# Two-layer graph network on one core: six instead of four tiles of gathered rows made by matmul per iteration of layer 0's last loop, keyed by the source's lower ten bits

## The chip, the cores and the metric

The kernel runs on one core of a Trainium2 chip. Its engines are TensorE (matmul, PE), VectorE (DVE), ScalarE (ACT), GpSimd (POOL) and SyncE (SP), each with its own queue of instructions, and they wait for each other on semaphores. The metric is the device time of one execution in microseconds.

## The reference, cut to what matters

12,500 nodes with 32 features and 212,500 edges sorted by destination. Two layers, each on a layer norm with ReLU of the features:

```python
h = jnp.maximum(_layernorm(x), 0.0)
# layer 0
msgs = (h * norm_src[:, None])[src]
agg = jax.ops.segment_sum(msgs, dst, num_segments=n) * norm_dst[:, None]
x = x + jax.nn.relu(agg @ weight + bias)
h = jnp.maximum(_layernorm(x), 0.0)
# layer 1: messages from h[src], edge features through an MLP, and edge_sh; segment_sum over dst
x = x + _L1_gnn_ref(h, ...)
```

`norm_src` and `norm_dst` are the inverse roots of the nodes' out and in degrees. What matters here is `[src]`: for each edge the row of its source node is fetched.

## The kernel before, in words

Nodes are padded to 12,800 (`NODES`), edges to 208 chunks of 1,024, a chunk being 8 tiles of 128 edges. A chunk's rows lie in one of four slots of `g` (`RING = 4`), one row an edge on 128 partitions.

Layer 0 has these stages. First the degrees are counted, while GpSimd already gathers raw rows of `x` for the 28 "early" chunks; VectorE sets the pace. Then `table1`, the normed features, is written to DRAM. In the "beside" loop (14 iterations) regular and early chunks alternate. In the "alone" loop (31 iterations of four chunks, j = 0 to 3) only regular chunks are left. Layer 1 follows (52 iterations) with gathers from `table2`.

A tile of rows gets into `g` in one of two ways. GpSimd gathers it: one indirect DMA a tile (line 431), in the order of chunks and tiles, once the chunk's indices have landed and its slot is free, which VectorE signals by making the one-hots of a later chunk (`onehot1_ready`). Or it is *made*, in the alone loop alone, for the last tile of each chunk (`MADE = 7`): the table is held in SBUF as three bf16 parts (`split`) in 7 groups of 128 keys with 16 nodes a key; a node's key is its number over 16. VectorE computes the edges' keys (line 958) and compares them with each group's key numbers (line 962, two groups an instruction; `source`), TensorE multiplies (line 644, 7 groups x 3 parts, 512 columns) and gets the key's 16 rows for each edge, VectorE takes the right one by the lower four bits (lines 971 and 977) into `g`. `source` and the PSUM bank are double buffers. `whole` (lines 372 and 374) is the load of the table that `split` is made from; it is issued on SyncE behind the table's store, and the loop's index loads are queued behind it.

In the alone loop the order of code is the order of work on each engine. For chunk j VectorE makes the next chunk's one-hots (line 909), then `next_rows`: the comparison for the tile after next and the choice of the next chunk's tile; then it waits for this chunk's segment sums and adds them to `acc_a` (line 921). At j = 1 (`LOOK`) it finishes a block of 512 nodes if its sums are complete: copy (line 1081), matmul on TensorE (line 676), layer norm, store to `table2`. TensorE runs the next tile's 21 matmuls, waits for this chunk's gathers and made tile, and sums by one-hot matmuls (line 610), which also need VectorE to have added the chunk before.

Of the kernel before, what the change touches and what calls it, by code (L numbers as in the profile page):

```python
# [68 lines left out]
GROUP = 16  # L69
GROUP_LOG = GROUP.bit_length() - 1  # L70
GROUPS = -(-NODES // (P * GROUP))
MADE = TILES - 1
M_ALL = RING * (REG_ITERS - A_ITERS)


def gnn_program(nc, x_rows, src_all, src_chunks, src_rows, dst_all, dst_chunks, edge_t, sh_chunks,
                w_l0, b_l0, w1, b1, w2, skip_w, sel_a, sel_b, ident_in, out):
    assert EARLY % RING == 0 and REG_ITERS > A_ITERS + 1
    assert BLOCKS % TABLE_PARTS == 0
    assert CHUNKS % (2 * HB // TILES) == 0 and CHUNKS % 2 == 0  # L80
    with ExitStack() as ctx:
# [41 lines left out]
        low = sb("low", [P, CHUNKS])  # L123
# [30 lines left out]
        keys = flat_b[:, 0:RING * P].bitcast(I32).rearrange("p (j e) -> p j e", e=P)  # L154
# [22 lines left out]
        low_i = acc_a[:, 5 * T_ALL:5 * T_ALL + CHUNKS].bitcast(I32)  # L177
# [114 lines left out]
        def taken(alone):  # L292
            return TILES - 1 if alone else TILES

        def landed1(i, alone):

            first_table = GATH * EARLY_ITERS
            if alone:
                return 16 * taken(True) * i + (first_table + GATH * A_ITERS - 16 * taken(True) * (A_ITERS - 1))
            return GATH * i + (first_table + GATH)  # L300

        def landed2(i):
            return GATH * i + (landed1(REG_ITERS - 1, True) + GATH)

        def number(i, j):

            return RING * i + (j - RING * A_ITERS)
# [6 lines left out]
        def _(sp):  # L314
# [25 lines left out]
            def load_key(c, j):  # L340

                row = src_rows[c:c + 1, MADE * P:] if isinstance(c, int) else src_rows[bass.ds(c, 1), MADE * P:]
                sp.dma_start(keys[:, j, :], row.to_broadcast([P, P])).then_inc(keys_in[j], 16)

            def load1(i, alone):
                for j in range(RING):

                    sp.wait_ge(gathered[j], landed1(i, alone))
                    sp.dma_start(idx[:, j, :], load_from(src_chunks, RING * i + (EARLY + RING + j))).then_inc(idx_in[j], 16)
                    if alone:  # L350
                        sp.wait_ge(key_ready, number(i, j) + 1)
                        load_key(RING * i + (EARLY + RING + j), j)
# [14 lines left out]
            for k in range(2):  # L367
# [3 lines left out]
            full = GROUPS - 1  # L371
            sp.dma_start(whole[:, 0:full, :], table1[0:full * P * GROUP, :].rearrange(
                "(k p b) f -> p k (b f)", p=P, b=GROUP)).then_inc(whole_in, 16)
            sp.dma_start(whole[0:(NODES - full * P * GROUP) // GROUP, full, :], table1[full * P * GROUP:, :].rearrange(
                "(p b) f -> p (b f)", b=GROUP)).then_inc(whole_in, 16)
# [8 lines left out]
            for j in range(RING):  # L384
                sp.wait_ge(gathered[j], landed1(REG_ITERS - 1, True))
                sp.dma_start(idx[:, j, :], src_chunks[j]).then_inc(idx_in[j], 16)
                sp.dma_start(sh[:, j, :, :], sh_chunks[j].rearrange("p (t d) -> p t d", d=4)).then_inc(sh_in[j], 16)
# [10 lines left out]
            with sp.Fori(0, ITERS - 1) as i:  # L398
                final = final_blocks(sp, RING * i + (LOOK - 1))
                for j in range(RING):  # L400
                    c = RING * i + j

                    sp.wait_ge(hidden_psum, 2 * c + 2)
                    sp.dma_start(ef[32 * j:32 * j + 32, :], load_from(edge_t, c + RING)).then_inc(ef_in[j], 16)
                    sp.wait_ge(gathered[j], landed2(i))
# [11 lines left out]
        def _(pool):  # L417
# [5 lines left out]
            def gather(i, table, iteration, free, tiles=TILES):  # L423

                for j in range(RING):
# [4 lines left out]
                    for t in range(tiles):  # L430
# [29 lines left out]
            gather(A_ITERS - 1, table1, A_ITERS + EARLY_ITERS, beside(A_ITERS - 1), taken(True))  # L460
            with pool.Fori(0, REG_ITERS - A_ITERS - 1) as i:
                gather(i, table1, i + (EARLY_ITERS + 1 + A_ITERS), alone(i), taken(True))
# [9 lines left out]
        def _(act):  # L472
# [76 lines left out]
            def coefs(i, j):  # L549
# [4 lines left out]
                act.wait_ge(gathered[j], landed2(i))  # L554
# [26 lines left out]
        def _(pe):  # L581
# [54 lines left out]
            def source_rows(m, b):  # L636

                if isinstance(m, int) and m >= M_ALL:
                    return
                pe.wait_ge(source_ready, m + 1)  # L640
                wait(pe, row_made, m - 1)
                for k in range(GROUPS):
                    for n in range(3):
                        mm = pe.matmul(ps[:, R_BANK + b, :], source[:, b, k, :], split[n][:, k, :],  # L644
# [3 lines left out]
            def beside_early(i):  # L648
                for pos, (is_early, k) in enumerate(UNITS):
# [4 lines left out]
                    else:  # L654
                        if UNITS[(pos + 1) % len(UNITS)][0]:
                            early_norms(2 * i + UNITS[pos + 1][1])
                        pe.wait_ge(gathered[k], landed1(i, False))
# [28 lines left out]
            source_rows(0, 0)  # L686
# [87 lines left out]
        def _(dve):  # L774
# [55 lines left out]
            for iota, m in ((iota_p, P), (iota_r, NR)):  # L830
# [13 lines left out]
            link(dve.tensor_scalar(low_i, src_i.rearrange("p (c t) -> p c t", t=TILES)[:, :, MADE],  # L844
                                   GROUP - 1, None, ALU.bitwise_and))
# [34 lines left out]
            dve.memset(whole[:, GROUPS - 1, :], 0.0).then_inc(whole_clear, 1)  # L880
# [71 lines left out]
            def make_source(m, j, b, load):  # L952

                if isinstance(m, int) and m >= M_ALL:
                    return
                dve.wait_ge(keys_in[j], 16 * (load + 1))
                wait(dve, source_ready, m)
                dve.tensor_scalar(key, keys[:, j, :], GROUP_LOG, None, ALU.logical_shift_right).then_inc(key_ready, 1)
                dve.wait_ge(key_ready, m + 1)
                for k in range(0, GROUPS, 2):  # L960
                    n = min(2, GROUPS - k)
                    ins = dve.tensor_tensor(source[:, b, k:k + n, :], key[:, None, :].to_broadcast([P, n, P]),  # L962
# [3 lines left out]
            def choose(m, c, j, b):  # L966

                if isinstance(m, int) and m >= M_ALL:
# [4 lines left out]
                    in0=iota_all[:, 0:GROUP, None].to_broadcast([P, GROUP, FEAT]), scalar=low[:, bass.ds(c, 1)],  # L973
                    in1=ps[:, R_BANK + b, :].rearrange("p (b f) -> p b f", f=FEAT),
                    op0=ALU.is_equal, op1=ALU.mult).then_inc(chosen_ready, 1)
                dve.wait_ge(chosen_ready, m + 1)
                dve.tensor_reduce(g[:, j, MADE, 0:FEAT], chosen, AX, ALU.add).then_inc(row_made, 1)

            def next_rows(i, j):

                m = number(i, j)
                i1, j1 = i + (j + 1) // RING, (j + 1) % RING
                i2, j2 = i + (j + 2) // RING, (j + 2) % RING
                make_source(m + 2, j2, j % 2, i2 - A_ITERS)
                choose(m + 1, RING * i1 + (EARLY + j1), j1, (j + 1) % 2)
# [65 lines left out]
            def alone(i):  # L1051
                for j in range(RING):
                    if not (isinstance(i, int) and j == RING - 1):
                        make_onehot(RING * i + (EARLY + j + 1), 1 - j % 2, onehot1_ready)
                    next_rows(i, j)
# [54 lines left out]
            dve.wait_ge(whole_in, 32)  # L1110
# [5 lines left out]
            choose(0, RING * A_ITERS + EARLY, 0, 0)  # L1116
            make_source(1, 1, 1, 0)
# [189 lines left out]
```

## Time and profile before

| | us |
|---|---|
| median of 3 runs | 4201.06 (4196.9 to 4211.59) |
| profiled execution | 4201.77 |
| its span | 4199.9 |
| alone stage (892 to 2020) | 1128 |
| busy: TensorE, VectorE, GpSimd | 3350.6, 2865.8, 3145.1 |

The time is the execution's; the span goes from its first to its last instruction, and 1.87 us lie around it. Busy time counts instructions at work. GpSimd's gap of 0.3 us between two gathers is shown as idle by "issue". Timelines give the start, the duration, and in brackets the idle time before with what ended it.

### The profile page before, as it was taken

The numbers are of one execution on the slowest core, as the hardware profiler recorded it, in microseconds if no ns is written. First come the engines' busy times: TensorE is split into PE (matmuls) and PEld (weight loads), VectorE is DVE, ScalarE is ACT, GpSimd is POOL, SyncE is SP. The second block draws the span as 40 slices with busy tenths as digits, with TensorE's granted clock in tenths as the row PEclk, the third lists the DMA queues.
The fourth block names the chain that finished last, engine by engine and source line by source line (L and its number), as shares of the span: only waits on it lengthen the run. The fifth ranks groups of instructions, "written<-read, shape, count | busy, mean of one in ns | idle before, by whom it ended". The sixth has DMA issues, their size and how long they took to land.

```text
span 4199.9 us, 74403 instructions
## 1 busy us (share of the span) xinstructions
PE 3350.6 (80%) x19469; PEld 2278.1 (54%) x19563; DVE 2865.8 (68%) x6134; ACT 745.9 (18%) x2424; POOL 3145.1 (75%) x3210
## 2 busy tenths in 40 slices
PE   4654444447877787777799999999999999999998
PEld 3543444434444443343466666666666666666666
DVE  9995444446666665555587777777777777777776
ACT  0000000010000000000433333333333333333332
POOL 7767777777777777777677777777777777777775
PEclk9998555558888888888899999999999999999998
DMA  2012111111111111111111111111111111111111
GB/s 54 14 32 56 38 38 38 38 27 21 23 23 22 23 23 22 21 22 21 25 29 29 28 28 28 30 28 28 28 28 29 28 28 28 30 28 28 28 29 18
DMA packets 238296, 119.48 MB, mean 28 GB/s; under 512 B 148880, under 2 KB 226065, under 8 KB 238161
## 3 DMA queue, kind: packets, MB, share of 16 engines
q0 software_dynamic: 102528, 52.70, 8.7%
q1 hardware_dynamic: 124969, 48.99, 5.2%
q10 hardware_dynamic: 10768, 17.44, 1.3%
q8 instruction: 12, 0.20, 0.0%
q14 instruction: 19, 0.16, 0.0%
HBM read 113.94 MB, written 4.92 MB: 28 GB/s over the span
## 4 chain that ended last, share of the span: by engine, by line
POOL 65%; issue 25%; DVE 6%; PE 1%; DVEq 1%; DMA 1%; POOLq 1%; ACT 0%; SPq 0%; ACTq 0%
POOL g L431 65%; DVE acc_b L858 4%; DVEq L858 0%; DMA g<-table,idx 0%; PE ps L610 0%; PE ps L644 0%; DMA x<-x_rows 0%; PE ps L676 0%; POOLq L429 0%; POOLq L247 0%; DMA table<-hn 0%; DVEq L865 0%; DVE xc L816 0%; DVE stat L818 0%; DVE stat L814 0%
## 5 line engine op out<-in xcount | busy, mean ns | idle before, releaser
L431 POOL DMA_INDIRECT g<-table,idx x2980 | 2925.1, 982 | 956.8 <-issue 902.8
L729 PE MATMUL ps<-w_s,hid 128*128 128x256 f32 x3328 | 887.5, 413 | 53.3 <-DVE prod_a L1162 46.0
L729 PEld LDWEIGHTS ps<-w_s,hid 128*128 128x128 f32 x3328 | 638.5, 202 | 496.4 <-issue 347.8
L644 PE MATMUL ps<-split_s,prod_a 128*128 128x512 bf16 x1674 | 578.8, 429 | 82.1 <-DVE prod_a L962 66.5
L1167 DVE TENSOR_REDUCE msg_b<-prod_b 128x128 f32<-128x1024 f32 x416 | 503.1, 1209 | 0.0
L558 ACT ACTIVATE q<-g,sh 128x32 f32<-128x32 f32 x1664 | 375.3, 308 | 666.7 <-DMA g<-table,idx 666.5
L717 PE MATMUL ps<-ef,w_s 32*64 32x512 f32 x832 | 471.9, 648 | 6.5 <-issue 6.4
L610 PE MATMUL ps<-onehot,g 128*33 128x68 f32 x2880 | 269.5, 263 | 254.1 <-issue 183.2
L610 PEld LDWEIGHTS ps<-onehot,prod_a 128*128 128x128 f32 x3328 | 398.3, 193 | 90.2 <-issue 84.1
L610 PE MATMUL ps<-onehot,prod_a 128*128 128x68 f32 x3328 | 405.9, 276 | 48.4 <-issue 43.2
L921 DVE TENSOR_TENSOR acc_a<-acc_a,ps 33x68 f32 (+1 forms) x416 | 90.4, 217 | 507.3 <-PE ps L610 412.9
L546 ACT ACTIVATE hid<-ps,b_s 64x512 f32<-64x512 f32 x416 | 281.2, 676 | 777.8 <-PE ps L717 777.6
L1152 DVE TENSOR_TENSOR prod_b<-ps,q 128x768 f32<-128x768 f32 x416 | 394.9, 949 | 23.7 <-issue 13.6
L610 PEld LDWEIGHTS ps<-onehot,g 128*33 128x33 f32 x2880 | 233.6, 137 | 323.8 <-issue 298.0
L1135 DVE TENSOR_TENSOR vsh<-g,sh 128x192 f32<-128x192 f32 x208 | 81.7, 393 | 469.4 <-ACT q L561 462.9
L644 PE MATMUL ps<-xc,prod_a 128*128 128x512 bf16 x837 | 346.2, 414 | 0.0
L909 DVE TENSOR_TENSOR onehot<-iota_all,dst_rel 128x544 f32<-128x544 f32 x416 | 299.1, 719 | 63.3 <-issue 55.1
L644 PEld LDWEIGHTS ps<-split_s,prod_a 128*128 128x128 bf16 x1736 | 175.3, 107 | 305.8 <-issue 106.7
L1162 DVE TENSOR_TENSOR prod_a<-ps,q 128x512 f32<-128x512 f32 x416 | 283.5, 682 | 0.0
L431 POOL DMA_INDIRECT g<-x_rows,idx x224 | 219.5, 980 | 70.1 <-issue 67.7
L593 PE MATMUL ps<-acc_b 128*128 128x100 bf16 x1664 | 172.7, 273 | 122.3 <-DVE acc_b L858 122.3
L610 PE MATMUL ps<-onehot,msg_b 128*56 128x68 f32 x3328 | 241.0, 226 | 0.0
(127 smaller groups left out, 2792.0 us busy)
## 6 DMA issues: line engine op xcount, KB each, us to landing
g<-table,idx POOLq DMA_INDIRECT x2980
ef<-edge_t SPq DMA_DIRECT2D x208, 128.0 KB
ef<-src_rows ACTq DMA_DIRECT2D x27, 512.0 KB, 3.6
prod_b<-src_rows SPq DMA_DIRECT2D x124, 64.0 KB, 2.9
idx<-src_chunks SPq DMA_DIRECT2D x416, 4.0 KB
g<-x_rows,idx POOLq DMA_INDIRECT x224
sh<-sh_chunks SPq DMA_DIRECT2D x208, 16.0 KB, 1.6
table<-hn ACTq DMA_DIRECT2D x5, 320.0 KB, 3.5
```

What stands on the lines that cost most here:

```text
L431: pool.indirect_dma_start(out=g[:, j, t, 0:FEAT], out_offset=None, in_=table, in_offset=bass.IndirectOffsetOnAxis(ap=idx[:, j, t:t + 1], a ...
L546: act.activation(hid[0:HID, h, :], ps[0:HID, H_BANK + h, :], ACT.Relu, bias=b1_s[:, 0:1]).then_inc(hidden_ready, 1)
L558: act.activation(q[:, j % 2, t // 4, 1:5, t % 4, :], g[:, j, t, 0:FEAT].rearrange("p (g i) -> p g i", i=MUL), ACT.Copy, scale=sh[:, j, t, ...
L593: mm = pe.matmul(deg, oh_p[:, b, t // QUAD, :, t % QUAD], oh_r[:, b, t // QUAD, :, t % QUAD], start=False, stop=False, skip_group_check=True)
L610: mm = pe.matmul(ps[0:m, S_BANK + b, col:col + WIN], r, oh(t), start=(t == 0), stop=(t == TILES - 1))
L644: mm = pe.matmul(ps[:, R_BANK + b, :], source[:, b, k, :], split[n][:, k, :], start=(k == 0 and n == 0), stop=(k == GROUPS - 1 and n == 2))
L717: pe.matmul(ps[0:HID, H_BANK + h, :], w1_s[32 * j:32 * j + 32, :], ef[32 * j:32 * j + 32, 512 * h:512 * h + 512], start=True, stop=True, t ...
L729: mm = pe.matmul(w_ps[h][:, t, :], hid[:, h, P * t:P * t + P], w2_s[:, :], start=True, stop=True)
L909: dve.tensor_tensor(onehot[:, b, :, :], iota_all[:, None, 0:WIN].to_broadcast([P, TILES, WIN]), dst_rel[:, bass.ds(c * TILES, TILES)][:, : ...
L1152: dve.tensor_tensor(here[:, 0:3, :, :, :].rearrange("p m t o i -> p m t (o i)"), w[:, None, :, 128:192].to_broadcast([P, 3, 4, MUL * MUL]) ...
L1162: dve.tensor_tensor(prod_a[:, b, 4 * h:4 * h + 4, :].rearrange("p t (g i o) -> p g t i o", g=2, o=MUL), w[:, :, 0:128].rearrange("p t (g i ...
L1167: dve.tensor_reduce(msg_b[:, b, 4 * h:4 * h + 4, 0:32].rearrange("p t (g o) -> p g t o", o=MUL), here, AX, ALU.add).then_inc(reduced, 1)
```

## The change

Of an iteration's 32 tiles six are made: the last two of the chunks j = 0 and 2, the last one of j = 1 and 3; GpSimd gathers 6, 7, 6 and 7. A node's key is now its lower ten bits: 8 groups of 128 keys, and 13 nodes a key, chosen by the upper bits. A make takes 8 x 3 matmuls of 416 columns, four comparisons of two groups, and a choice over 13 rows. `next_rows` becomes `rows_of`: for each tile of the next chunk VectorE compares for the tile that follows and then chooses. The table's load takes rows of one node (128 B) in eight loads and a ninth for the rest, instead of runs of 16 nodes (2 KB) in one and a rest. `low` holds only made tiles' values.

```diff
-GROUP = 16
-MADE = TILES - 1
-M_ALL = RING * (REG_ITERS - A_ITERS)
+GROUPS = 8
+KEYS = GROUPS * P
+GROUP = -(-NODES // KEYS)
+FULL, LAST = NODES // KEYS, NODES % KEYS // P
+MADE = (2, 1, 2, 1)
+MADE_ALL = sum(MADE)
+M_ALL = MADE_ALL * (REG_ITERS - A_ITERS)
...
-        def taken(alone):
-            return TILES - 1 if alone else TILES
+        def taken(j, alone):
+            return TILES - MADE[j] if alone else TILES
...
+        def made_in(i, j):
+            i, j = (i, j) if j < RING else (i + 1, j - RING)
+            first = MADE_ALL * i + (MADE_AT[j] - MADE_ALL * A_ITERS)
+            return [(first + k, MADE_AT[j] + k, j, TILES - MADE[j] + k) for k in range(MADE[j])]
...
-            sp.dma_start(whole[:, 0:full, :], table1[0:full * P * GROUP, :].rearrange(
-                "(k p b) f -> p k (b f)", p=P, b=GROUP)).then_inc(whole_in, 16)
+            by_key = table1[0:FULL * KEYS, :].rearrange("(b k p) f -> k p b f", k=GROUPS, p=P)
+            for k in range(GROUPS):
+                sp.dma_start(whole[:, k, 0:FULL * FEAT].rearrange("p (b f) -> p b f", f=FEAT),
+                             by_key[k]).then_inc(whole_in, 16)
...
             def alone(i):
                 for j in range(RING):
-                    source_rows(number(i, j) + 1, (j + 1) % 2)
-                    pe.wait_ge(gathered[j], landed1(i, True))
-                    pe.wait_ge(row_made, number(i, j) + 1)
+                    for m, p, _, _ in made_in(i, j + 1):
+                        source_rows(m, p)
+                    pe.wait_ge(gathered[j], landed1(i, j, True))
+                    pe.wait_ge(row_made, made_in(i, j)[-1][0] + 1)
...
-            def next_rows(i, j):
-                m = number(i, j)
-                make_source(m + 2, j2, j % 2, i2 - A_ITERS)
-                choose(m + 1, RING * i1 + (EARLY + j1), j1, (j + 1) % 2)
+            def rows_of(i, k):
+                for m, p, j, t in made_in(i, k):
+                    i_made = i + k // RING
+                    after, j_after = place_after(p)
+                    make_source(m + 1, after, j_after, i_made + (1 if after == 0 else 0) - A_ITERS)
+                    choose(m, p, j, t)
```

On VectorE the chunk j = 1 of the alone loop has, between its one-hots and the reading of its bounds, one make before (line 958 key, 962 comparisons into `source`, 971 choice, 977 reduction into `g`; `prod_a` is the buffer that holds `source`, `chosen` and the key):

```order
L909 TENSOR_TENSOR onehot<-iota_all,dst_rel 128x544
L958 TENSOR_SCALAR prod_a<-prod_b 128x128
L959 REGISTER_ALU
L962 TENSOR_TENSOR prod_a<-prod_a,first 128x256 x3
L962 TENSOR_TENSOR prod_a<-prod_a,first 128x128
L971 ISA
L971 SCALAR_TENSOR_TENSOR prod_a<-iota_all,low,ps 128x16x32
L977 TENSOR_REDUCE g<-prod_a 128x32
```

The same place in the changed kernel (lines 986, 990, 999, 1006 are the four kinds):

```order
L936 TENSOR_TENSOR onehot<-iota_all,dst_rel 128x544
L986 TENSOR_SCALAR prod_a<-prod_b 128x128
L987 REGISTER_ALU
L990 TENSOR_TENSOR prod_a<-prod_a,first 128x256 x4
L999 ISA
L999 SCALAR_TENSOR_TENSOR prod_a<-iota_all,low,ps 128x13x32
L1006 TENSOR_REDUCE g<-prod_a 128x32
L986 TENSOR_SCALAR prod_a<-prod_b 128x128
L987 REGISTER_ALU
L990 TENSOR_TENSOR prod_a<-prod_a,first 128x256 x4
L999 ISA
L999 SCALAR_TENSOR_TENSOR prod_a<-iota_all,low,ps 128x13x32
```

A second comparison and choice (and its reduction, the next row) stand in the chunk's turn, each choice behind a wait for TensorE's rows.

On GpSimd the alone loop before, with one row a chunk's gathers:

```order
L444 ISA
L431 DMA g<-table,idx 128x32 x7
L444 REGISTER_ALU
L431 DMA g<-table,idx 128x32 x7
L444 REGISTER_ALU
L431 DMA g<-table,idx 128x32 x7
L444 REGISTER_ALU
L431 DMA g<-table,idx 128x32 x7
```

And in the changed kernel:

```order
L464 ISA
L451 DMA g<-table,idx 128x32 x6
L464 REGISTER_ALU
L451 DMA g<-table,idx 128x32 x7
L464 REGISTER_ALU
L451 DMA g<-table,idx 128x32 x6
L464 REGISTER_ALU
L451 DMA g<-table,idx 128x32 x7
```

Two gathers an iteration are gone; the waits between chunks stay.

## Rows read from the trace of the kernel before

**Rows 1.** The page's chain that ended last, by engine and by line.

```profile
POOL 65%; issue 25%; DVE 6%; PE 1%; DVEq 1%; DMA 1%; POOLq 1%; ACT 0%; SPq 0%; ACTq 0%
```

**Rows 2.** Busy time by window: PE, PEld, DVE, ACT, POOL, granted clock, DMA, GB/s.

```profile
892.00:2020.00 1128.00, 867.61 (x4707) 453.06 (x4799) 656.21 (x1747) 37.34 (x75) 851.71 (x869) 0.85 0.14 22
2020.00:4199.90 2179.90, 2042.42 (x11340) 1435.43 (x11340) 1653.93 (x3020) 695.30 (x2317) 1626.32 (x1665) 0.95 0.15 28
```

**Rows 3.** Waits of GpSimd from 945.8 to 2008.5: total, times, longest.

```profile
POOL g L431 <- DVE onehot L909: 12.4, 15, 8.2
```

**Rows 4.** Timeline of VectorE: additions of sums at j = 1, first, second, last.

```profile
945.89 0.22 DVE L921 TENSOR_TENSOR acc_a<-acc_a,ps 33x68 f32 x1 [1.78 <-issue]
...
979.76 0.22 DVE L921 TENSOR_TENSOR acc_a<-acc_a,ps 33x68 f32 x1 [1.78 <-issue]
...
2008.27 0.22 DVE L921 TENSOR_TENSOR acc_a<-acc_a,ps 33x68 f32 x1 [3.53 <-PE ps L610]
```

**Rows 5.** Line 1081, a block's copy: count, ns min/median/max, first and last start.

```profile
L1081 DVE COPY ef<-acc_a x25: 418/419/631, 946.7 to 2028.0; 33x512 f32 x25
```

**Rows 6.** Timeline of VectorE over one period with a block, from mark to mark.

```profile
1081.55 0.22 DVE L921 TENSOR_TENSOR acc_a<-acc_a,ps 33x68 f32 x1 [1.78 <-issue]
...
1092.50 0.73 DVE L909 TENSOR_TENSOR onehot<-iota_all,dst_rel 128x544 f32<-128x544 f32 x1 [0.33 <-DVE hn L1098]
...
1097.48 0.22 DVE L921 TENSOR_TENSOR acc_a<-acc_a,ps 33x68 f32 x1 [1.08 <-issue]
...
1104.18 0.22 DVE L921 TENSOR_TENSOR acc_a<-acc_a,ps 33x68 f32 x1 [1.07 <-issue]
...
1105.64 0.22 DVE L958 TENSOR_SCALAR prod_a<-prod_b 128x128 int32<-128x128 int32 x1
...
1107.11 1.07 DVE L971 SCALAR_TENSOR_TENSOR prod_a<-iota_all,low,ps 128x512 f32<-128x512 f32 x1
1108.22 0.69 DVE L977 TENSOR_REDUCE g<-prod_a 128x32 f32<-128x512 f32 x1
1110.17 0.22 DVE L921 TENSOR_TENSOR acc_a<-acc_a,ps 33x68 f32 x1 [1.26 <-issue]
...
1116.32 0.22 DVE L921 TENSOR_TENSOR acc_a<-acc_a,ps 33x68 f32 x1 [1.78 <-issue]
```

**Rows 7.** Groups by shape, 945.8 to 2008.5: busy us, mean ns, idle before.

```profile
L962 DVE TENSOR_TENSOR prod_a<-prod_a,first 128x256 bf16<-128x256 int32 x360 | 131.7, 421 | 4.1
...
L962 DVE TENSOR_TENSOR prod_a<-prod_a,first 128x128 bf16<-128x128 int32 x120 | 34.2, 285 | 0.0
```

**Rows 8.** Timeline of TensorE in the same period.

```profile
1082.80 2.08 PE L676 MATMUL ps<-w_l_s,ef 33*128 33x33 f32 x8 [4.13 <-DVE ef L1081]
...
1090.95 1.13 PE L610 MATMUL ps<-onehot,g 128*33 128x68 f32 x16
1094.75 1.03 PE L644 MATMUL ps<-split_s,prod_a 128*128 128x512 bf16 x2 [2.67 <-DVE prod_a L962]
...
1101.04 1.14 PE L610 MATMUL ps<-onehot,g 128*33 128x68 f32 x16
1102.11 0.61 PE L644 MATMUL ps<-split_s,prod_a 128*128 128x512 bf16 x2
...
1106.75 1.14 PE L610 MATMUL ps<-onehot,g 128*33 128x68 f32 x16
```

**Rows 9.** Timeline of SyncE's queue, the table's load before (start, issue time).

```profile
312.82 0.38 SPq L372 DMA_DIRECT2D acc_b<-table  x1
```

**Rows 10.** Timeline of GpSimd, the 33rd gather from the table.

```profile
350.81 1.28 POOL L431 DMA_INDIRECT g<-table,idx  x1 [0.30 <-issue]
```

**Rows 11.** DMA queues: packets, MB, share of 16 engines' span.

```profile
q0 software_dynamic: 102528, 52.70, 8.7%
q1 hardware_dynamic: 124969, 48.99, 5.2%
```

More of the change, by code:

```diff
@@ L68 @@
 MW = 56
-GROUP = 16
-GROUP_LOG = GROUP.bit_length() - 1
-GROUPS = -(-NODES // (P * GROUP))
-MADE = TILES - 1
-M_ALL = RING * (REG_ITERS - A_ITERS)
+GROUPS = 8
+KEYS = GROUPS * P
+KEY_LOG = KEYS.bit_length() - 1
+GROUP = -(-NODES // KEYS)
+FULL, LAST = NODES // KEYS, NODES % KEYS // P
+WHOLE_LOADS = GROUPS + 1
+MADE = (2, 1, 2, 1)
+MADE_ALL = sum(MADE)
+MADE_AT = tuple(sum(MADE[:j]) for j in range(RING))
+M_ALL = MADE_ALL * (REG_ITERS - A_ITERS)
 def gnn_program(nc, x_rows, src_all, src_chunks, src_rows, dst_all, dst_chunks, edge_t, sh_chunks,
@@ L122, in gnn_program @@
         split_s = sb("split_s", [P, 2, GROUPS, GROUP * FEAT], BF16)
[L123 removed]
+        low = sb("low", [P, M_ALL])
         first = sb("first", [P, GROUPS])
@@ L290, in gnn_program, with landed1, landed2, place_after @@
         GATH = 16 * TILES
-        def taken(alone):
-            return TILES - 1 if alone else TILES
-        def landed1(i, alone):
+        def taken(j, alone):
+            return TILES - MADE[j] if alone else TILES
+        def landed1(i, j, alone):
             first_table = GATH * EARLY_ITERS
+            n = 16 * taken(j, True)
             if alone:
-                return 16 * taken(True) * i + (first_table + GATH * A_ITERS - 16 * taken(True) * (A_ITERS - 1))
+                return n * i + (first_table + GATH * A_ITERS - n * (A_ITERS - 1))
             return GATH * i + (first_table + GATH)
[L302 to L307, printed above, removed]
+        def landed2(i, j):
+            return GATH * i + (landed1(REG_ITERS - 1, j, True) + GATH)
+        def made_in(i, j):
+            i, j = (i, j) if j < RING else (i + 1, j - RING)
+            first = MADE_ALL * i + (MADE_AT[j] - MADE_ALL * A_ITERS)
+            return [(first + k, MADE_AT[j] + k, j, TILES - MADE[j] + k) for k in range(MADE[j])]
+        def place_after(p):
+            p = (p + 1) % MADE_ALL
+            j = max(j for j in range(RING) if MADE_AT[j] <= p)
+            return p, j
+        def beyond_made(m):
+            return isinstance(m, int) and m >= M_ALL
         w_ps = [ps[:, W_BANK + 2 * b:W_BANK + 2 * b + 2, :].rearrange("p b (u w) -> p (b u) w", w=256)
@@ L421, in _, with gather @@
                       allow_small_or_imprecise_dtypes=True).then_inc(iota_done, 1)
-            def gather(i, table, iteration, free, tiles=TILES):
+            def gather(i, table, iteration, free, alone=False):
                 for j in range(RING):
@@ L429, in gather @@
                     pool.sem_inc(slots_opened, 1)
-                    for t in range(tiles):
+                    for t in range(taken(j, alone)):
                         pool.indirect_dma_start(
@@ L459, in _ @@
                 gather(i, table1, i + (EARLY_ITERS + 1), beside(i))
-            gather(A_ITERS - 1, table1, A_ITERS + EARLY_ITERS, beside(A_ITERS - 1), taken(True))
+            gather(A_ITERS - 1, table1, A_ITERS + EARLY_ITERS, beside(A_ITERS - 1), True)
             with pool.Fori(0, REG_ITERS - A_ITERS - 1) as i:
-                gather(i, table1, i + (EARLY_ITERS + 1 + A_ITERS), alone(i), taken(True))
+                gather(i, table1, i + (EARLY_ITERS + 1 + A_ITERS), alone(i), True)
             pool.wait_ge(table2_out, 16 * BLOCKS)
@@ L685, in _ @@
             pe.wait_ge(split_ready, 1)
-            source_rows(0, 0)
+            for m, p, _, _ in made_in(A_ITERS, 0):
+                source_rows(m, p)
             with pe.Fori(A_ITERS, REG_ITERS - 1) as i:
@@ L949, in more_windows, with make_source @@
                         dve.wait_ge(x_added, n)
-            def make_source(m, j, b, load):
-                if isinstance(m, int) and m >= M_ALL:
+            def make_source(m, p, j, load):
+                if beyond_made(m):
                     return
-                dve.wait_ge(keys_in[j], 16 * (load + 1))
+                if p == MADE_AT[j]:
+                    dve.wait_ge(keys_in[j], 16 * (load + 1))
                 wait(dve, source_ready, m)
-                dve.tensor_scalar(key, keys[:, j, :], GROUP_LOG, None, ALU.logical_shift_right).then_inc(key_ready, 1)
+                dve.tensor_scalar(key, keys[:, p, :], KEYS - 1, None, ALU.bitwise_and).then_inc(key_ready, 1)
                 dve.wait_ge(key_ready, m + 1)
```

68 lines of the change are left out of this document (36 added, 32 removed).

## The prediction

> **What bounds the kernel now.** I read the chain of waits first: GpSimd's gathers carry 65% of the span and another 25% is "issue", the gap ahead of each gather [rows 1]. The windows then separate the stages. The change acts in one of them, the "alone" stage of layer 0, from about 892 to 2020 us: TensorE is busy 868 of 1128 us at a mean granted clock of 0.85, VectorE 656, and neither looks like the limit [rows 2]. In that stage GpSimd waited for VectorE only 12.4 us [rows 3], so it paces the loop. The loop has 31 iterations of four chunks. Its pace is read at the addition of sums of the second chunk (j = 1), which I call the mark: first at 945.89 us, last at 2008.27, 30 periods, 35.41 us each [rows 4]. With 28 gathers a period that is 1.265 us a gather.
>
> The mean hides two kinds of iterations. After the mark, VectorE finishes one block of nodes (copy, matmul, layer norm, some 10 us) if the block is complete. There are 25 such blocks [rows 5]; the last stands behind the loop and the one at 2009 us behind the last mark, so 23 of the 30 periods hold a block and 7 don't. The first period of all shows how long a block period takes when GpSimd is ahead and VectorE waits for nobody: 945.89 to 979.76, 33.87 us [rows 4]. GpSimd's bound is thus only 1.5 us above VectorE's own work in three periods out of four. This is the reading on which everything rests: a busy share of 58% is a mean over block and other periods and over waits, and leaves almost nothing in a block period.
>
> **What the change removes.** 28 gathers an iteration become 26, so GpSimd's bound falls to 26 × 1.265 = 32.9 us. Over 31 iterations it is 62 gathers or 78 us, if GpSimd goes on setting the pace.
>
> **What it adds to an iteration: six made tiles instead of four.** On VectorE a made tile costs, from the start of the key at 1105.64 to the end of the reduction at 1108.91, 3.27 us [rows 6]. With eight groups the last comparison has 256 elements instead of 128, 421 ns instead of 285 [rows 7], +0.14. Choosing and reducing run over 416 instead of 512 elements; scaled with size, 1.07 and 0.69 us lose 0.20 and 0.13 [rows 6]. A make is then 3.08 us, and 33.87 + 2 × 3.08 - 4 × 0.19 = 39.3 us is VectorE's own work in a block period. That alone is above the old 35.4.
>
> On TensorE a made tile had 21 matmuls: from 1102.11 to 1106.75 at the full clock, 4.64 us [rows 8]. It gets 24 of 416 columns: 24 × 0.221 × 416/512 = 4.31 us. After an idle stretch the same 21 took 6.29 us, 1094.75 to 1101.04, the first ones spaced as at the lower level of the clock (1.2 instead of 2.4 GHz), 1.65 us more [rows 8]. The segment sums behind them start at once and take 1.1 us.
>
> **A block period worked through.** Times from the mark at 1081.55. VectorE ends the block, makes one-hots and the next comparison, and TensorE starts the following made tile 13.2 us after the mark, having idled 2.67 us [rows 6, 8]; now 13.3. This tile (the first of two for the next iteration's chunk 0) takes 4.31 + 1.65 = 5.95 and ends at 19.3. VectorE meanwhile adds the sums of the third chunk (15.93 before, 15.7 now), makes the one-hots and the comparison of the second tile (18.5), waits, and chooses from 19.5 to 21.0. TensorE runs the second tile to 23.6 and the segment sums to 24.8; VectorE makes another comparison, chooses from 23.8 to 25.3, reads its bounds (1.07 of issue [rows 6]) and adds at 26.5; the same step was at 22.6 before. The next chunk has one make: rows on TensorE 24.8 to 29.1, sums to 30.3, VectorE adds at 32.3. The chunk of the next mark has two: rows 30.3 to 34.6; the second tile's comparison is made behind this chunk's one-hots and is there at 34.9; rows 34.9 to 39.2, choice to 40.8, 1.78 of bounds, the mark at 42.6. I take 42.5 us. Between 39.3 and 42.5 lie the waits of VectorE for rows, three times about 1 us, as two rows matmul groups in one chunk last 8.6 us and the VectorE work beside them less.
>
> **A period without a block.** TensorE: 6 × 4.31 + 4 × (1.14 + 0.1) = 30.8 us, and about 1 us of waits for comparisons: 32. GpSimd's 32.9 doesn't add to it, because it has filled the ring of four chunks during the block period before.
>
> **Sum of the stage.** 23 × 42.5 + 7 × 32 = 1201.5 us against 1062.4 measured [rows 4]: +139. What hid the makes was GpSimd's own time; that cover is gone, and GpSimd will wait some 270 us instead of 12.
>
> **The rest.** Up to the first mark five tiles are made instead of three; some of that falls into TensorE's idle time, and at the end the last chunks no longer wait for gathers: +2 together, bounds -5 and +9. Three more small VectorE instructions (0.22 us each by the key's row [rows 6]) stand ahead of the degree count: +0.6. The keys' loads grow but come an iteration early: 0.
>
> The load of the whole table changes form. Rows of one node, 128 B, take the place of runs of 2 KB: 12,800 pieces instead of some 800. It is issued on SyncE at 312.8 us [rows 9], and the next index loads, which GpSimd needs for its gather at 350.8 [rows 10], queue behind it. The packets of this queue took 5.2% of 16 × 4199.9 us over 124,969, 28 ns each; those of the gathers 57 ns [rows 11]. 12,800 of them over 16 engines are 22 to 46 us, so 38 us hide all or all but some 11 with the landing. GpSimd sets the pace in that stage, and a stall there is paid. I take +3, nearer to the row of the queue itself; bounds 0 and 11. The Trainium skill (DMA: Bandwidth & Descriptors, Specifications) wants at least 512 B a piece for line rate and speaks against this load; no row before has a large load of 128 B pieces.
>
> Together 139 + 2 + 0.6 + 3 = +144.6 on the profiled execution's 4201.77 us, which is 0.7 above the median of the runs: 4346.
>
> **A rule weighed.** A granted clock of 0.85 in this stage stands beside 0.95 in layer 2, where TensorE is busy 94% [rows 2]; the engine that idles less has more of its time at the upper level. The Trainium skill (TensorE: Matmul & The Clock Gate, Part 1) has two levels and lets activity release the lower one. By that, the fuller TensorE would not fall after the block; 23 × 1.65 = 38 us less, 4308. The row of 2.67 us of idle ahead of the slow tile remains after the change, so I keep the 1.65.
>
> **Rivals.**
> *GpSimd stays the limit: faster.* The two extra makes would hide in TensorE's and VectorE's idle time, block periods stay at 33.9 and others at 32.9: 23 × 33.9 + 7 × 32.9 = 1010, -52 on the stage: 4155. The point of decision is a block period of (1062.4 - 7 × 32)/23 = 36.5 us, 2.6 above the free one. For it speaks VectorE's 58%. Against it: VectorE had no wait in the free 33.87 us, and two makes are 6.2 us of its own instructions. 6%.
> *Only VectorE's instructions count.* TensorE's rows run wholly beside them: 39.3 and 31: 1121, +58: 4266. It needs rows to come early enough in the two-tile chunks, which the order of code doesn't allow at full length. 10%.
> *The clock falls more often.* If one more tile in each block period and one in the others start at the lower level, and the table load stalls by 11: 30 × 1.65 + 8 = 58 more: 4404. 12%.
> *The change doesn't do what it says,* or gains and losses cancel near a block period of 36.5: about 4201. 3%.
>
> **How the numbers follow.** The forecast has 69%: 4346. The range takes in VectorE's bound below and the clock's above: 4266 to 4410. About 0.3% is what a measurement of this kernel can tell from no change. Faster by more only in the first rival, 0.06; within it 0.03; slower 0.91.
>
> **What will show it.** Marks 42 to 43 us apart with a block and 31 to 33 without; GpSimd waiting for the one-hots a few hundred us in this stage instead of 12; VectorE waiting for the rows' PSUM in two-tile chunks; TensorE busier than 868 us there; no wait of GpSimd for indices at 350. I am wrong if block periods stay below 36.5, or if the stage keeps its length and the time moves elsewhere.

## The result, and the profile after

The changed kernel takes 4360.11 us (median of 8 runs, 4355.62 to 4362.66) against 4203.85 for the kernel before on the same chips (8 runs, 4196.9 to 4211.59): a ratio of 1.0371, 95% interval 1.0359 to 1.0382. The forecast was 4346 in a range of 4266 to 4410. The profiled execution of the changed kernel has a span of 4359.5 us, 159.6 more than the one before.

In the page of the changed kernel, the busy times and the chain of work that ended last, by engine and by line:

```profile
PE 3548.8 (81%) x21422; PEld 2441.0 (56%) x21423; DVE 3044.8 (70%) x6572; ACT 745.6 (17%) x2424; POOL 3101.4 (71%) x3148
...
POOL 46%; issue 22%; DVE 15%; PE 10%; DVEq 5%; ACT 1%; DMA 1%; POOLq 0%; SPq 0%; ACTq 0%
```

Before, GpSimd held 65% of the chain and VectorE and TensorE together 7% [rows 1]. Now it is 46% against 25%. Gathers were taken away, and the chain left GpSimd for the two engines that make rows instead.

The windows, as in [rows 2], of the alone stage's first 1128 us and of layer 1:

```profile
892.00:2020.00 1128.00, 934.65 (x5790) 538.96 (x5790) 733.13 (x1917) 34.49 (x67) 708.30 (x711) 0.90 0.13 22
2180.00:4359.50 2179.50, 2037.96 (x11324) 1434.48 (x11324) 1651.50 (x3017) 695.02 (x2317) 1630.47 (x1664) 0.95 0.15 28
```

Layer 1's engines are busy as before; how long its two windows are follows from where I set their starts. In the alone stage TensorE (first figure after the length) and VectorE (third) are busier than before, and GpSimd (fifth) fell from 852 to 708 us in a stretch of the same length, which is no longer the whole stage. Over the 30 periods between the first and the last mark, before and then after, the granted clock rose from 0.86 to 0.92:

```profile
945.90:2008.30 1062.40, 833.34 (x4534) 434.73 (x4624) 621.48 (x1679) 23.30 (x69) 802.75 (x827) 0.86 0.14 22
```

```profile
948.90:2163.50 1214.60, 1029.06 (x6424) 591.52 (x6424) 795.68 (x2099) 23.29 (x69) 762.83 (x774) 0.92 0.13 22
```

The waits from the first mark to the last, 948.8 to 2163.5 us (total us, times, longest):

```profile
POOL g L451 <- DVE onehot L936: 227.9, 46, 13.9
...
DVE acc_a L948 <- issue: 165.7, 121, 1.9
PE ps L665 <- DVE prod_a L990: 95.5, 68, 3.3
DVE prod_a L999 <- PE ps L665: 91.4, 74, 1.6
PE ps L698 <- DVE ef L1110: 87.1, 23, 3.8
```

GpSimd waits 227.9 us for VectorE's one-hots, where it waited 12.4 [rows 3]. TensorE waits for comparisons (line 990), and VectorE waits about as long for the rows that TensorE makes of them (line 999): work is handed over in turn, and neither engine alone is full. The 165.7 us ahead of line 948 are VectorE's reading of the chunks' bounds. The 23 waits of line 698 are the 23 blocks.

The marks in VectorE's timeline (first, nineteenth, twentieth, last; L948 is the line of L921 before):

```profile
948.93 0.22 DVE L948 TENSOR_TENSOR acc_a<-acc_a,ps 33x68 f32 x1 [1.90 <-issue]
...
1721.83 0.22 DVE L948 TENSOR_TENSOR acc_a<-acc_a,ps 33x68 f32 x1 [1.90 <-issue]
...
1754.45 0.22 DVE L948 TENSOR_TENSOR acc_a<-acc_a,ps 33x68 f32 x1 [1.90 <-issue]
...
2163.46 0.22 DVE L948 TENSOR_TENSOR acc_a<-acc_a,ps 33x68 f32 x1 [1.58 <-issue]
```

The first 18 periods all hold a block: (1721.83 - 948.93) / 18 = 42.94 us each. The next one holds none: 32.62. All 30 take 1214.53 us against 1062.38 [rows 4], +152.15, and the other 7 are (1214.53 - 23 x 42.94) / 7 = 32.4 on the mean.

**One block period** of the changed kernel, which answers to [rows 6], VectorE first:

```profile
1077.75 0.22 DVE L948 TENSOR_TENSOR acc_a<-acc_a,ps 33x68 f32 x1 [1.90 <-issue]
...
1093.54 0.22 DVE L948 TENSOR_TENSOR acc_a<-acc_a,ps 33x68 f32 x1 [1.19 <-issue]
...
1097.26 0.93 DVE L999 SCALAR_TENSOR_TENSOR prod_a<-iota_all,low,ps 128x416 f32<-128x416 f32 x1 [0.93 <-PE ps L665]
...
1101.46 0.93 DVE L999 SCALAR_TENSOR_TENSOR prod_a<-iota_all,low,ps 128x416 f32<-128x416 f32 x1 [1.05 <-PE ps L665]
...
1104.19 0.22 DVE L948 TENSOR_TENSOR acc_a<-acc_a,ps 33x68 f32 x1 [1.18 <-issue]
...
1110.03 0.22 DVE L948 TENSOR_TENSOR acc_a<-acc_a,ps 33x68 f32 x1 [1.22 <-issue]
...
1117.42 0.93 DVE L999 SCALAR_TENSOR_TENSOR prod_a<-iota_all,low,ps 128x416 f32<-128x416 f32 x1 [1.35 <-PE ps L665]
...
1120.87 0.22 DVE L948 TENSOR_TENSOR acc_a<-acc_a,ps 33x68 f32 x1 [1.90 <-issue]
```

And TensorE in the same period, answering to [rows 8]:

```profile
1081.01 0.87 PE L665 MATMUL ps<-split_s,prod_a 128*128 128x416 bf16 x2
...
1091.03 0.52 PE L665 MATMUL ps<-split_s,prod_a 128*128 128x416 bf16 x2 [2.76 <-DVE prod_a L990]
...
1092.63 0.90 PE L665 MATMUL ps<-split_s,prod_a 128*128 128x416 bf16 x2
...
1102.32 0.53 PE L665 MATMUL ps<-split_s,prod_a 128*128 128x416 bf16 x2
...
1106.64 1.14 PE L630 MATMUL ps<-onehot,g 128*33 128x68 f32 x16
...
1112.88 0.53 PE L665 MATMUL ps<-split_s,prod_a 128*128 128x416 bf16 x2 [0.78 <-DVE prod_a L990]
```

The additions of sums come 15.79, 26.44, 32.28 and 43.12 us after the mark; 15.7, 26.5, 32.3 and 42.6 were forecast. VectorE's three waits for rows are in both two-tile chunks, 0.93 and 1.05 in one and 1.35 in the other. TensorE starts low twice in this period (pairs of matmuls of 0.87 to 0.90 instead of 0.52 us are its lower level): with the tile behind the block's own matmuls, ahead of which it idled 3.78 us, and with part of the next tile, behind an idle stretch of 2.76 us. A make's matmuls at the upper level take 1106.64 - 1102.32 = 4.32 us; 4.31 was forecast.

The second low start isn't in every block period. In the one just before, from the mark at 1035.03 to 1077.75, TensorE idles 1.89 us at that place and stays at the upper level:

```profile
1048.31 0.52 PE L665 MATMUL ps<-split_s,prod_a 128*128 128x416 bf16 x2 [1.89 <-DVE prod_a L990]
...
1052.01 0.51 PE L665 MATMUL ps<-split_s,prod_a 128*128 128x416 bf16 x2
...
1053.75 0.52 PE L665 MATMUL ps<-split_s,prod_a 128*128 128x416 bf16 x2 [1.05 <-DVE prod_a L990]
```

It then waits 1.05 us for the second tile's comparison, and the period is 42.72 us long instead of 43.12. Of the 23 block periods 14 have this low start and take 43.1 on the mean, 9 don't and take 42.7.

**Where the 159.6 us of spans are.** To the first gather from `table1`, 1.2; from there to the first mark, 1.8; the 30 periods, 152.15; from the last mark to the last block's copy, -2.5; layer 1 behind that copy, 6.9, where no instruction was changed. The 8 runs of before spread by 15 us, so I give the 6.9 no cause.

**The table load** in the queue of SyncE (start, issue time), answering to [rows 9], and the transfers of 310 to 335 us (KB each, median us from issue to landing):

```profile
313.58 11.96 SPq L392 DMA_DIRECT2D acc_b<-table  x8
325.58 1.45 SPq L394 DMA_DIRECT2D acc_b<-table  x1
327.39 0.36 SPq L368 DMA_DIRECT2D idx<-src_chunks  x1
```

```profile
acc_b<-table SPq DMA_DIRECT2D x8, 192.0 KB, 5.6
...
acc_b<-table SPq DMA_DIRECT2D x1, 64.0 KB, 3.9
```

The two parts of the same load before:

```profile
acc_b<-table SPq DMA_DIRECT2D x1, 1536.0 KB, 8.7
...
acc_b<-table SPq DMA_DIRECT2D x1, 64.0 KB, 9.5
```

The last load, issued at 325.58, lands 3.9 us later, so the 12,800 pieces of 128 B are there about 16 us after the first issue, under the forecast's lower bound of 22. The runs of 2 KB were there about 10 us after theirs. GpSimd never waits for indices behind the load.

### The profile page after: what moved, and what is told of

Same layout as the page of the kernel before. It is cut to its first block, busy times and chain, and to the rows that moved or that the text cites. A ratio compares the mean times of both kernels' runs of the same rounds, so it can differ in the third digit from the quotient of the medians.

```text
span 4359.5 us, 79031 instructions
## 1 busy us (share of the span) xinstructions
PE 3548.8 (81%) x21422; PEld 2441.0 (56%) x21423; DVE 3044.8 (70%) x6572; ACT 745.6 (17%) x2424; POOL 3101.4 (71%) x3148
## 4 chain that ended last, share of the span: by engine, by line
POOL 46%; issue 22%; DVE 15%; PE 10%; DVEq 5%; ACT 1%; DMA 1%; POOLq 0%; SPq 0%; ACTq 0%
POOL g L451 46%; PE ps L665 8%; DVE acc_b L885 4%; DVE prod_a L990 3%; DVE prod_a L999 2%; DVEq L953 1%; DVEq L952 1%; PE ps L698 1%; DVE prod_a L986 1%; ACT acc_b L557 0%; DVEq L885 0%; DVEq L258 0%; DVE hn L1127 0%; PE ps L630 0%; DVEq L957 0%
## 5 line engine op out<-in xcount | busy, mean ns | idle before, releaser
L451 POOL DMA_INDIRECT g<-table,idx x2918 | 2881.4, 987 | 1160.0 <-issue 874.0
L665 PE MATMUL ps<-split_s,prod_a 128*128 128x416 bf16 x2976 | 825.8, 362 | 112.9 <-DVE prod_a L990 109.6
L665 PE MATMUL ps<-xc,prod_a 128*128 128x416 bf16 x1488 | 534.5, 359 | 0.0
L665 PEld LDWEIGHTS ps<-split_s,prod_a 128*128 128x128 bf16 x2976 | 292.1, 103 | 384.7 <-issue 156.1
L948 DVE TENSOR_TENSOR acc_a<-acc_a,ps 33x68 f32 (+1 forms) x416 | 90.4, 217 | 477.7 <-PE ps L630 309.8
L630 PE MATMUL ps<-onehot,g 128*33 128x68 f32 x2880 | 253.3, 254 | 134.6 <-issue 73.6
L630 PEld LDWEIGHTS ps<-onehot,g 128*33 128x33 f32 x2880 | 218.8, 130 | 190.5 <-issue 161.1
L990 DVE TENSOR_TENSOR prod_a<-prod_a,first 128x256 bf16<-128x256 int32 x744 | 266.5, 420 | 6.4
```

Source lines behind the costliest of these rows:

```text
L451: pool.indirect_dma_start(out=g[:, j, t, 0:FEAT], out_offset=None, in_=table, in_offset=bass.IndirectOffsetOnAxis(ap=idx[:, j, t:t + 1], a ...
L630: mm = pe.matmul(ps[0:m, S_BANK + b, col:col + WIN], r, oh(t), start=(t == 0), stop=(t == TILES - 1))
L665: mm = pe.matmul(ps[:, R_BANK + b, 0:GROUP * FEAT], source[:, b, k, :], split[n][:, k, :], start=(k == 0 and n == 0), stop=(k == GROUPS - ...
L990: ins = dve.tensor_tensor(source[:, p % 2, k:k + n, :], key[:, None, :].to_broadcast([P, n, P]), first[:, k:k + n, None].to_broadcast([P, ...
```

## The experiments

My theory was that the count of made tiles costs the time: VectorE and TensorE hand rows over in turn, and with two more tiles and a block this takes longer than GpSimd needs. The rivals were the new key and its load, one of the two engines by itself, and the order within the chunk. The edits are against the changed kernel where nothing else is said, cut to what matters. Three of the kernels were timed 4 to 10 times and have a ratio with its interval; each of the others is one profiled execution, and what it shows is read from its trace.

**The two parts of the change apart.** First the new keys with four tiles, one a chunk:

```diff
-MADE = (2, 1, 2, 1)
+MADE = (1, 1, 1, 1)
```

> The new keys, the 13-row choice and the 128 B load of the table, but one made tile a chunk as before (four an iteration). If the two extra tiles are the cause: GpSimd's 28 gathers set the pace again, 30 periods of the alone loop in 1062 us (35.4 each), GpSimd waits some 12 us for one-hots there, time 4203 within 8. If the keys or the load cost time (a stall of GpSimd near 350 us, slower periods): over 4225.

Measured: 4220.41 us, a ratio of 1.002 (1.001 to 1.0029) to the kernel before. Its marks run from 943.28 to 2019.91 us, 35.9 a period instead of 35.4. The keys and the load are not what costs, yet the time is some 10 us over the one before (4210.48 in the same runs), a little more than I expected. GpSimd still sets the pace; its gathers from 950 to 2000 us (busy, mean ns, idle before), first of this run, then of the kernel before:

```profile
L451 POOL DMA_INDIRECT g<-table,idx x806 | 798.3, 990 | 251.7 <-issue 241.5 <-DVE onehot L936 10.1
```

```profile
L431 POOL DMA_INDIRECT g<-table,idx x817 | 793.8, 972 | 256.9 <-issue 244.5 <-DVE onehot L909 12.4
```

A gather lasts 990 instead of 972 ns. Over 30 x 28 gathers this is 15 us, about all that the loop grew by (14.2).

Then six tiles with the old keys (16 nodes a key, seven groups):

```diff
-GROUPS = 8
-KEYS = GROUPS * P
...
-GROUP = -(-NODES // KEYS)
...
+GROUP = 16
...
+GROUPS = -(-NODES // (P * GROUP))
...
-                dve.tensor_scalar(key, keys[:, p, :], KEYS - 1, None, ALU.bitwise_and).then_inc(key_ready, 1)
+                dve.tensor_scalar(key, keys[:, p, :], GROUP_LOG, None, ALU.logical_shift_right).then_inc(key_ready, 1)
```

With them go the choice by the lower four bits and the load in runs of 2 KB, as before.

> Six made tiles, but the old keys: seven groups, 16 nodes a key, table loaded in 2 KB runs. If the count of tiles is the cause, each tile costs VectorE 3.27 instead of 3.1 us and TensorE 4.64 instead of 4.31: block periods 44, others 33.8, 30 periods 1249 us, time about 4390, slower than the changed kernel. If the new keys are the cause: at most 4250.

Measured: 4626.96 us, 237 over what I expected, and none of that is in the alone stage. There the 30 periods take 1241.65 us (1249 expected), 43.9 each with a block. The rest lies at the start, in GpSimd's timeline:

```profile
40.30 0.97 POOL L448 DMA_INDIRECT g<-x_rows,idx  x1 [0.30 <-issue]
41.58 250.46 POOL L448 DMA_INDIRECT g<-x_rows,idx  x1 [0.30 <-issue]
292.34 0.95 POOL L448 DMA_INDIRECT g<-x_rows,idx  x1 [0.30 <-issue]
```

One gather stands for 250.46 us, until VectorE has counted the degrees, and the gathers that should have been done beside the count come afterwards. I ran the same kernel again, timed, to see whether that was an accident.

> Six tiles with the old keys again, since one gather lasted 250 us in the degree count of its first run, outside the stage. If that was one execution's accident: 4360 + 27 us that the alone loop was longer (1241.7 against 1214.5), about 4387. If this kernel always falls into it: about 4627 in every run.

Measured: 4618.21 us (4615.87 to 4621.63), a ratio of 1.099 (1.0971 to 1.1008), with the same gather of 250.46 us. So it belongs to this program. The next run has one more VectorE instruction ahead of the count (against this kernel):

```diff
             for k in range(GROUPS):
                 link(dve.tensor_scalar(first[:, k:k + 1], part[:, :], float(P * k), None, ALU.add))
+            link(dve.tensor_scalar(first[:, 0:1], part[:, :], 0.0, None, ALU.add))
```

> Six tiles with the old keys, as in the run that had a gather of 250 us during the degree count, and one more small VectorE instruction (a repeat of the first group's offset, about 0.2 us) ahead of that count, so that it has eight there as the changed kernel has. If the lock-out hangs on how the two engines' instructions happen to meet in time, it is gone, and the time is 4618 - 250 = about 4370. If it belongs to this program (its code, its buffers), it stays: 4618.

Measured: 4386.32 us, near the 4390 first expected of six tiles with the old keys. The long gather is gone. VectorE and GpSimd in this run, the added instruction first (line 873), then the count (line 883) and the gathers beside it:

```profile
33.89 0.15 DVE L873 TENSOR_SCALAR first<-part 128x1 f32<-128x1 f32 x1
...
38.86 1.45 DVE L883 TENSOR_TENSOR acc_b<-prod_a,msg_b 128x512 bf16<-128x512 bf16 x4
...
41.36 1.45 DVE L883 TENSOR_TENSOR acc_b<-prod_a,msg_b 128x512 bf16<-128x512 bf16 x4
```

```profile
39.52 0.94 POOL L448 DMA_INDIRECT g<-x_rows,idx  x1 [0.30 <-issue]
40.76 0.95 POOL L448 DMA_INDIRECT g<-x_rows,idx  x1 [0.30 <-issue]
```

The gathers come every 1.25 us, two in each of VectorE's steps of 2.50 us. The last run of this group is the changed code with the numbers of before: four tiles, old keys (against the first kernel with the old keys).

```diff
 GROUP = 16
...
-MADE = (2, 1, 2, 1)
+MADE = (1, 1, 1, 1)
```

> The changed code with the numbers of the kernel before: four tiles, one a chunk, old keys. By my theory (the count of tiles is what costs) the alone loop goes back to 35.4 us a period and the time to 4204, within 12. If the new code's order or its larger per-chunk bookkeeping cost something by themselves, over 4225. If the lock-out of the degree count belongs to the new code with seven groups, a gather of 250 us appears there too and the time is about 4450.

Measured: 4440.4 us, with a gather of 253.19 us at the start; the alone loop itself takes 1064.1 us, as before (1062.4). So the new code costs nothing there by its order, and the lock-out goes with the seven groups in the new code. Clear of it, the loop's 30 periods give a table:

| us for 30 periods | four tiles | six tiles |
|---|---|---|
| old keys | 1064.1 | 1240.8 (with the added instruction) |
| new keys | 1076.6 | 1214.5 |

Six tiles cost 138 us with the new keys and 177 with the old; the keys cost 12 where GpSimd sets the pace and give back 26 where it doesn't. The count of tiles is the cause.

**Which engine, TensorE or VectorE?** A third of the matmuls that make rows is left out, those of the third bf16 part; the rows lose their lowest bits.

```diff
-                    for n in range(3):
+                    for n in range(2):
```

> The changed kernel without the third bf16 part of the table in the products (the rows lose their lowest bits): 16 matmuls a tile instead of 24, VectorE as it was. If the period is VectorE's own work plus waits for rows: block periods fall to VectorE's 39.6, others to 30 to 33, time about 4277. If TensorE alone sets the period: 6 x 1.44 less, 34 to 35 us a period, time about 4170. If only VectorE counts: 42.9 as it was, 4360.

Measured: 4302.09 us; the loop takes 1167.4, 47 less than the changed kernel, block periods 41.0 where 39.6 was forecast. Its window from first to last mark and its waits there:

```profile
943.24:2110.64 1167.40, 841.87 (x4984) 468.08 (x4984) 794.05 (x2098) 23.29 (x69) 754.81 (x774) 0.86 0.15 22
```

```profile
PE ps L665 <- DVE prod_a L990: 235.1, 110, 4.7
```

TensorE's wait for comparisons rises from 95.5 to 235.1 us and its clock over the periods falls from 0.92 to 0.86 in the mean. Of 6 x 8 matmuls less, at 4.32 / 24 = 0.18 us each 8.6 us, 1.9 came off a block period; the rest went into waits and the lower clock. VectorE's waits for rows fell from 91.4 to 45.5 us, so that most of the 41.0 us is its own work, which stands above the 35.4 us of before.

Then VectorE: three of four comparisons a tile. The keys of the last two groups are left out, and edges from their nodes get rows of zeros.

```diff
-                for k in range(0, GROUPS, 2):
+                for k in range(0, GROUPS - 2, 2):
```

> The changed kernel with three comparisons a made tile instead of four (the last two groups stay zero, so rows of those keys are lost); TensorE as it was. Three of the six comparisons lie on the path of a block period by the trace, 0.34 us each: block periods 41.9, 30 periods shorter by about 28 us, time about 4332. If TensorE alone sets the period: 42.9 as it was. If VectorE alone does: six times 0.34, block periods 40.9.

Measured: 4328.88 us; the loop takes 1176.8, 37.7 less, block periods 41.67 (41.9 forecast). Four comparisons of 0.42 us overlap and take 1.43, so one less saves 0.34 and six save 2.0 us; they gave 42.94 - 41.67 = 1.3 a block period. Cutting either engine's work helps by a part, since the path goes from one engine to the other: 1.3 of 2.0 us on VectorE, 1.9 of 8.6 on TensorE.

**What the block costs.** All 25 blocks are taken out of the loop and finished behind it (ScalarE's part too; one wait more stands ahead of the loop):

```diff
-                    if j == LOOK:
-                        next_block(pe, blocks1, final_blocks(pe, RING * i + (EARLY + LOOK)), mid_block)
...
-                        next_block(dve, blocks1, final, block_of_sums)
```

> The changed kernel with all 25 blocks finished behind the alone loop, none in it. If the block is what makes 42.9 of 32.6 us: all 30 periods at 32.6, 978 instead of 1214.5 us, and then 24 more blocks in a row at some 10.5 us, time about 4380. If something else in the first 18 iterations makes them long (the clock, the gathers): 42.9 stays there and the blocks come on top, over 4550.

Measured: 4381.31 us. The loop's window, and behind it that of the blocks alone (24 starts to the 25th):

```profile
949.58:1936.65 987.07, 905.27 (x6240) 527.60 (x6238) 668.20 (x1500) 0.00 (x0) 751.82 (x766) 1.00 0.16 25
1954.54:2199.11 244.57, 49.80 (x192) 46.54 (x192) 134.32 (x625) 24.35 (x72) 0.00 (x0) 0.50 0.02 6
```

Without blocks the 30 periods take 987.07 / 30 = 32.90 us on the mean: the first seven 31.6 to 32.0, while GpSimd is still ahead, from the ninth on 33.1 to 33.5 (the last 32.6), where GpSimd waits for nobody. That is its 26 gathers, forecast at 26 x 1.265 = 32.9: the gain that the change was counted to bring at its best is there. A block by itself takes 244.57 / 24 = 10.19 us, and in the changed kernel a block period is 42.94 - 32.4 = 10.5 longer than another. Before, that block lay under GpSimd's 35.4; now nothing covers it. TensorE's granted clock is 1.00 over the loop, in which it waits for comparisons for 8.5 us in all. The Trainium skill (TensorE: Matmul & The Clock Gate, Part 1) lets activity release the lower level; these rows agree.

**The order within the chunk.** The first comparison for the chunk after the block is made ahead of the block, so that TensorE doesn't idle behind it:

```diff
+            def next_source(i, k, n):
+                m, p, _, _ = made_in(i, k)[n]
+                after, j_after = place_after(p)
+                make_source(m + 1, after, j_after, i + k // RING + (1 if after == 0 else 0) - A_ITERS)
...
+                    if not (k == LOOK + 2 and n == 0):
+                        next_source(i, k, n)
...
+                        next_source(i, LOOK + 2, 0)
```

> The changed kernel with one VectorE step moved: the comparison that TensorE waits 2.8 us for behind a block is made ahead of the block. If VectorE and TensorE hand the period to each other, only the first wait of VectorE (0.9 us) goes: block periods 42.1 instead of 42.9, time about 4340. If TensorE's idle time behind the block and its slow start set the period: 38.6, time about 4260.

Measured: 4363.27 us, a ratio of 1.0379 (1.0361 to 1.0396) to the kernel before: no gain, and neither expectation was met; block periods are 43.4 on the mean. TensorE in one of them, 44.1 us long:

```profile
1080.37 2.08 PE L698 MATMUL ps<-w_l_s,ef 33*128 33x33 f32 x8 [5.10 <-DVE ef L1117]
...
1089.60 0.53 PE L665 MATMUL ps<-split_s,prod_a 128*128 128x416 bf16 x2
...
1093.65 0.34 PE L665 MATMUL ps<-xc,prod_a 128*128 128x416 bf16 x1
1096.23 0.77 PE L665 MATMUL ps<-split_s,prod_a 128*128 128x416 bf16 x2 [2.24 <-DVE prod_a L990]
```

The tile behind the block now starts without a wait (1089.60) and at the upper level. But TensorE idles 5.10 us ahead of the block instead of 3.78, and 2.24 ahead of the second tile, whose comparison is late since VectorE still has the same work to do after the block. The wait and the low start moved on by one tile. In 14 of the 23 block periods it is so, and they take 44.0; in the other 9 the second tile stays at the upper level, and they take 42.4, 0.3 less than the like ones of the changed kernel. Here a low start costs 1.6 us of the period, there 0.4.

**Where the double tiles stand**, in the chunks j = 1 and 3 instead of 0 and 2 (one wait more stands ahead of the loop):

```diff
-MADE = (2, 1, 2, 1)
+MADE = (1, 2, 1, 2)
```

> The changed kernel with the two-tile chunks at j = 1 and 3 instead of 0 and 2: same work an iteration, other places beside the block. If the sum of the work on both engines decides, block periods 42 to 44, time 4350 to 4375; the second tile behind the block then waits for a comparison made after it, so I take 43.5. If the placing was what cost: under 40, time under 4300.

Measured: 4393.51 us, over the expected 4350 to 4375; block periods 44.0 on the mean (43.5 expected), others 32.5. The loop takes 1238.9 us, 24 of the 33 us that the run is longer than the changed kernel. The place is worth about 1.1 us a block period, and the changed kernel has the better one of the two.

No version was faster than the kernel before. Not tried: a smaller block on VectorE, with the one-hots or a part of the layer norm on ScalarE, which is busy 34.49 of 1128 us; and five tiles, which the double buffers with their even count don't take as they are.

## Why the prediction was right, and where it missed

**The bound.** That GpSimd led by only 1.5 us over VectorE in a block period was the reading on which the sign rested. It holds: without blocks the loop falls to 32.90, about GpSimd's bound, with them block periods rise to 42.94, and four tiles stay at 35.4 to 35.9. The size of GpSimd's new waiting, "some 270 us", doesn't follow from the sum: 1201.5 - 30 x 32.9 is 215, and 227.9 were measured.

**The stage, +139 forecast and +152 measured,** is the term that was mis-sized. Block periods are 42.94 instead of 42.5 (10 of the 13 us), others 32.4 instead of 32 (3), as TensorE waits 1.0 and 0.8 us for comparisons there and I had 1 in all. The step behind it is the last of the worked period, "rows 34.9 to 39.2, choice to 40.8, 1.78 of bounds, the mark at 42.6". The first three additions came within 0.1 us of it. In the period shown, TensorE got the comparison 0.2 us later than I had it (35.1), the choice was done 0.4 later (41.2), and the bounds were read in 1.90 instead of 1.78. And I rounded the 42.6 down.

**The table load, +3 forecast, 0 measured.** I put 12,800 pieces at 22 to 46 us from packet rows of two queues, while the load was there after some 16, ahead of GpSimd's first need. "Nearer to the row of the queue itself" was right in direction and still too dear. With the prologue's 0.6 it was 3.6; the first table gather came 1.2 later. The Trainium skill (DMA: Bandwidth & Descriptors, Specifications) has pieces under 512 B miss the line rate, and the rows agree in direction, 16 us against 10 for the same 1,600 KB, though issuing the nine loads alone took some 13 of the 16. The load was short enough to be covered either way.

**The ends, +2 forecast, -0.7 measured** (1.8 and -2.5). **Outside the sum,** 6.9 us in layer 1, of the size of the runs' spread. The sum: 144.6 + 13.2 - 2.4 - 2.7 + 6.9 = 159.6.

**The rule on the clock** that I weighed, 38 us less if the fuller TensorE didn't fall after the block, came true in part, and I had its price wrong. In 9 of the 23 block periods the tile behind the wait stays at the upper level, in 14 it starts low; I had kept the low start, 1.65 us, in all of them. But a period without it is only 0.4 us shorter, 42.7 against 43.1, as TensorE then waits for the second tile's comparison. My own working had that comparison at 18.5 and the first tile's end at 19.3, so at most 0.8 of the 1.65 could have been saved; 23 x 0.4 is 9 us, not 38. That the total came out so close owes something to this: it hardly depends on a clock that I had forecast wrong for 9 periods.

**The rivals.** GpSimd as the limit (4155) is excluded by its 227.9 us of waiting. VectorE's instructions alone (4266) would need block periods of 39.3; even with a third of the rows gone they are 41.0. That the clock falls more often (4404) is not seen: the period shown has two low starts, as the one before the change had (pairs of 1.03 us from 1084.81, which [rows 8] leave out, and from 1094.75), 9 of the 23 have one fewer, and the clock over the periods rose from 0.86 to 0.92.

## What to carry to other kernels

A pace-setting engine's lead must be read in the iterations with the most other work, not from busy shares of the stage: 58% busy hid a lead of 1.5 us, and what was free under 35.4 us, the 10-us block, was paid in full once it was no longer under it. Where two engines hand a tile back and forth, their waits add to the path although neither is full, and moving one step earlier moves the wait to the next hand-over. For the same reason a stretch at the lower clock costs what no other wait covers: 0.4 us of a period in the changed kernel, 1.6 with one step moved. After a change elsewhere, look at the stages it didn't touch for a single instruction of unusual length.

## What the runs showed of the hardware

**A gather can be held by VectorE for a whole loop.** In three runs of two programs one indirect gather lasted 250.46 and 253.19 us beside VectorE's run of bf16 comparisons, and ended 0.8 us after its last one. In one of the programs a VectorE instruction of 0.15 us ahead of that run took it away. Where gathers get through, VectorE's step is 2.50 us, twice the 1.25 from gather to gather; where they don't, it is 2.45. Its comparisons in the first run with the long gather, while that lasted:

```profile
43.66 1.42 DVE L882 TENSOR_TENSOR acc_b<-prod_a,msg_b 128x512 bf16<-128x512 bf16 x4
...
46.11 1.42 DVE L882 TENSOR_TENSOR acc_b<-prod_a,msg_b 128x512 bf16<-128x512 bf16 x4
```

In the normal case the gathers come no slower beside VectorE's comparisons: behind the count they are 1.25 us apart too (292.34 and 293.59 in the first run). VectorE's step is 0.05 us longer beside them. The mean durations of one comparison don't show this price: with GpSimd shut out they are 420 ns in one program and 406 in the other, and 418 with the gathers. The Trainium skill (SBUF — State Buffer, the section on its two separate sides) tells of a port pair that VectorE and GpSimd share, where the loser "fully blocks" for the whole instruction. The rows agree that GpSimd can be stopped fully; here it lasted over some 800 VectorE instructions, not one. Whether the added instruction acted by its 0.15 us or by moving the code behind it stays open.

**Gathers differ by some ns between programs** that issue them alike: 972 and 975 ns with the old keys and four tiles, 990 with the new; with six tiles and the new keys 986, 973 with one of four comparisons left out, and 975 with all four and a third of the matmuls left out. Neither the number of comparisons nor how busy the loop is sorts them, so the cause isn't settled.
